# Low halves of queries and keys in a row, other tiles for scores, values and expert products, ten more products of zeros

## The chip, the cores and the metric

One Trainium2 chip, all 8 cores, one launch. Each core works on 2 of the 16 batch items and the cores exchange nothing. The metric is the device time in microseconds of the slowest core.

## What is computed

The input x (16 items, 256 tokens, 128 features) is normalised per token. The result is x plus two branches on the normalised xn:

```
xn   = layernorm(x)
attn = einsum(q, k) * decay / sqrt(8)          # 16 heads of 8, decay lower triangular
y    = einsum(attn, v)
yn   = (y - mean) / sqrt(var + eps) * gn_weight + gn_bias   # mean, var over tokens and a head
z    = xn                                       # second branch, two rounds
for _ in range(2):
    zn      = rmsnorm(z, norm_w)
    combine = top 2 of 4 groups, the better of 2 experts in each   # weights per token, 8 experts
    h       = silu(einsum(zn, w1))              # 8 experts, hidden 256
    z       = z + sum over experts of combine * einsum(h, w2)
out  = x + yn @ W_o.T + z
```

Everything is float32.

## The kernel before

A core has 512 tokens in four tiles of 128, two for each item. The script of each engine is written out by hand; they meet only in semaphores, and each engine keeps its program order.

There are two rounds (r = 0, 1), one for each round of the second branch. A round has 16 steps (s = 0 to 15), one for each of K = 16 hidden tiles (8 experts, two tiles of 128 each). A step on TensorE is an "up": three products of 512 columns that multiply high and low halves of the weights and of zn (`expert_up`, lines 428 to 430; the first two steps are cut in halves of 256 columns, `half_up`). ScalarE puts Silu on it (`hidden`, line 649). For tile k it needs `up[k % 2]` free, so up k waits for hidden tile k - 2. An expert's "down" is eight products of 128 columns, two for each token tile, in the trace 16 matmul rows of lines 456 and 458 (`expert_down`); VectorE then weighs its four token tiles by the combine weights and adds them (`weigh`, line 780). The experts 6 and 7 come in `ending`, in an order of their own, after step 15.

All other work hangs on these steps. The tables `PE_AT`, `ACT_AT`, `DVE_AT` and `POOL_AT` say at which (round, step) an engine does it, after its own work of the step; within a step the order is that of the function `others`: on TensorE logits, down, project, keys_values, state, score, values, head_mean, output; on VectorE router parts, low halves of weights, weighing, parts, keys, state, masks, moments, attention. The entries of `down`, `score` and `values` are positions in lists: the second six of `down` are round 1, the second eight of `score` are the second item. The names this document uses:

- In the head, TensorE multiplies WARM products of zeros (line 586) until the first tiles of zn are there, transposes them (line 398), multiplies FILL = 4 more (line 590) and transposes the second two. ScalarE makes the high half zhi (line 627), VectorE the low half zlo (line 749).
- Attention: x_transpose (line 404), xT on ScalarE (line 654), `ret_proj` (line 500) projects queries (m = 0) and keys (m = 1) into the banks `score[0]` and `score[1]`. ScalarE writes the high half of each (`ret_parts_high`, line 659), VectorE the low half (`ret_parts_low`, line 878) and from the queries q1, two products (line 883). SyncE waits for both high and both low halves, stores them to DRAM in three DMAs (line 355), waits for them, and loads them back in another arrangement in five (lines 363 and 366, tiles qblk and kstack). Then it does the second item.
- `ret_score` (line 530) makes one of eight score tiles of an item. It waits for the loads at n = 0, and for the mask of score n - 2. `ret_mask` (line 902) multiplies with the decay on VectorE. `ret_av` (lines 540 and 543) makes values and adds the state; `ret_stats` (line 908) on VectorE and `group_moments` on GpSimd (lines 994 to 1001) make moments, `ret_head_mean` (line 555) means them, ScalarE copies (line 674), `group_affine` on GpSimd (lines 1008 to 1019) makes scale and bias, ScalarE applies them (`ret_norm`, line 678, tile ynT), `ret_out` (line 560) is the output product and `ret_add` (line 915) adds it into total. total is started by GpSimd (line 985) after the combine weights of round 1.
- Between the rounds: `ending`, weighings, sums of squares (lines 634 and 757), 1/rms on GpSimd (line 980), zn (line 763), and the transposes of round 1, with the values of the first item beside them.

In `ret_score`, the waits are these:

```python
if n == 0:
    pe.wait_ge(s_stack[b], 16 * (GH + 1))
...
wait(pe, s_A, b * TB * G + n - 1)
```

And SyncE's store begins with these:

```python
sp.wait_ge(s_parts_hi, 2)
sp.wait_ge(s_parts_lo, 2)
```

Of the kernel before, what the change touches and what calls it, by code (L numbers as in the profile page):

```python
# [19 lines left out]
ALU = mybir.AluOpType  # L20
# [4 lines left out]
P = 128  # L25
B, T, D = 16, 256, 128
BC = B // CORES
ITEM = BC * T
TI = ITEM // P
TB = T // P  # L30
# [12 lines left out]
K = E * FC  # L43
# [2 lines left out]
RMS_EPS = 1e-6  # L46
TOPK_EPS = 1e-9

WARM = 24
FILL = 4  # L50
LAST = E - 1
WHOLE = E - 2
# [11 lines left out]
    "keys_values": ((0, 4), (0, 5)),  # L64
    "state": ((0, 6), (0, 7)),
    "down": ((0, 6), (0, 7), (0, 9), (0, 11), (0, 13), (0, 15),
             (1, 8), (1, 9), (1, 11), (1, 12), (1, 13), (1, 15)),
    "score": ((0, 11), (0, 11), (0, 12), (0, 12), (0, 13), (0, 13), (0, 14), (0, 14),
              (0, K + 1), (0, K + 1), (1, 4), (1, 4), (1, 9), (1, 9), (1, 11), (1, 11)),
    "values": ((0, K), (0, K), (1, 12), (1, 12)),  # L70
    "head_mean": ((1, 3), (1, 14)),
    "output": ((1, 7), (1, 15)),
}
ACT_AT = {
    "w1_high": (None, (0, 1), (0, 3), (0, 5)),
    "tanh": ((0, 2), (1, 2)),
    "parts": ((0, 2), (0, 3)),
    "values": ((0, 4), (0, 5)),
    "mean": ((1, 3), (1, 14)),
    "norm": ((1, 5), (1, 15)),  # L80
}
DVE_AT = {
    "router": ((0, 0, 0, 0, 0, 0, 2, 2, 2, 3, 3, 3, 3, 3, 3),
               (0, 0, 0, 0, 0, 0, 2, 2, 2, 2, 2, 2, 3, 3, 3)),
    "w1_low": (None, (0, 1), (0, 3), (0, 5)),
    "parts": ((0, 2), (0, 4)),
    "keys": ((0, 4), (0, 5)),
    "state": ((0, 6), (0, 7)),
    "moments": ((0, K + 1), (1, 12)),
    "attention": ((1, 8), (1, 15)),  # L90
}
POOL_AT = {
    "moments": ((0, K + 1), (1, 12)),
    "total": (1, 4),
    "affine": ((1, 3), (1, 14)),
}


# [88 lines left out]
def program(nc, x, head, w_proj, w1, w2, tail, decay, out):  # L187
    qk_dram = nc.dram_tensor("query_key_parts", (BC, GH, DH, COPIES, G, 2, T), F32, kind="Internal").ap()

    with ExitStack() as ctx:  # L190
        def sb(name, shape, dt=F32):
            return ctx.enter_context(nc.sbuf_tensor(name, shape, dt))

        def bank(name):
            return ctx.enter_context(nc.psum_tensor(name, [P, 512], F32))

        def sem(name):
            return ctx.enter_context(nc.semaphore(name))
# [7 lines left out]
        def tail_of(name):  # L206
            return tl[:, TAIL[name][0]:TAIL[name][1]]
# [17 lines left out]
        zn = sb("zn", [P, TI, D])  # L225
# [21 lines left out]
        parts = sb("parts", [P, 4, ITEM], F32R)  # L247
        kstack = sb("kstack", [ROWS, BC, G, T], F32R)
        qblk = sb("qblk", [ROWS, GH, BC, G, T], F32R)
        q1 = sb("q1", [P, BC, P])  # L250
# [14 lines left out]
        score = [bank(f"score{n}") for n in range(2)]  # L265
# [26 lines left out]
        s_zn = sem("s_zn")  # L292
# [53 lines left out]
        def _(sp):  # L346
# [37 lines left out]
            for n, _, tiles in halves():  # L384
                sp.wait_ge(s_acc, acc_of(1, LAST, tiles[-1]))
                sp.dma_start(out.rearrange("(b p t) d -> b p (t d)", b=BC, t=TB)[n],
                             total[:, tiles[0]:tiles[-1] + 1, :].rearrange("p t d -> p (t d)")).then_inc(s_out, 16)
# [3 lines left out]
        def _(pe):  # L391
# [192 lines left out]
            pe.wait_ge(s_zeros, 1)  # L584
            for _ in range(WARM):
                pe.matmul(up[0][:, 0:T], zeros[:, 0:P], zeros[:], start=True, stop=True)  # L586
# [132 lines left out]
        def _(dve):  # L719
            def layernorm():  # L720
                dve.wait_ge(s_x, 16)
                for n, _, tiles in halves():
                    both = slice(tiles[0], tiles[-1] + 1)
                    for t in tiles:
                        dve.bn_stats(stats[:, t, :], xin[:, t, :]).then_inc(s_stats, 1)
                    for t in tiles:
                        dve.wait_ge(s_stats, t + 1)
                        dve.bn_aggr(mv[:, t, :], stats[:, t, :]).then_inc(s_mv, 1)
                    dve.wait_ge(s_mv, tiles[-1] + 1)
                    dve.tensor_scalar(ab[:, 0, both], mv[:, both, 1], 1.0 + RMS_EPS, RMS_EPS * LN_EPS, ALU.mult,  # L730
                                      ALU.add).then_inc(s_ab, 1)
                dve.tensor_scalar(ab[:, 1, :], mv[:, :, 1], LN_EPS, None, ALU.add).then_inc(s_ab, 1)

            def layernorm_apply(dst, row, powers, tiles, done):

                dve.wait_ge(s_ln_pow, powers)
                for t in tiles:
                    dve.tensor_scalar(dst[:, t, :], xin[:, t, :], mv[:, t, 0:1], scales[:, row, t:t + 1],
                                      ALU.subtract, ALU.mult).then_inc(done, 1)

            def weights_low(g):
                dve.wait_ge(s_w1hi[g], 1)
                cols = slice(g * WG, (g + 1) * WG)
                dve.tensor_tensor(w1lo[:, cols, :], w1nat[:, cols, :], w1hi[:, cols, :].bitcast(F32), ALU.subtract)\
                    .then_inc(s_w1lo[g], 1)
# [130 lines left out]
            def ret_parts_low(m):  # L876
                dve.wait_ge(s_parts_hi, m + 1)
                dve.tensor_tensor(parts[:, 3 * m, :], score[m][:, :], parts[:, 1 + m, :].bitcast(F32), ALU.subtract)\
                    .then_inc(s_parts_lo, 1)
                if m == 0:  # L880
                    dve.wait_ge(s_tail, 16)
                    for b in range(BC):
                        dve.tensor_tensor(q1[:, b, :], score[m][:, b * T + P:(b + 1) * T], tail_of("qdecay"), ALU.mult)\
                            .then_inc(s_q1, 1)

            def ret_k0(b):
# [31 lines left out]
            def others(r, s):  # L918
                if r == 1 and s == 0:
                    logits_sum(r)  # L920
                for part in due(DVE_AT["router"][r], s):
                    router(r, part)
                for g in due(DVE_AT["w1_low"], (r, s)):
                    weights_low(g)
                for n in due(PE_AT["down"], (r, s)):
                    for t in range(TI):
                        weigh(*divmod(n, WHOLE), t)
                for m in due(DVE_AT["parts"], (r, s)):
                    ret_parts_low(m)
                for b in due(DVE_AT["keys"], (r, s)):  # L930
                    ret_k0(b)
                for b in due(DVE_AT["state"], (r, s)):
                    ret_state(b)
                for n in due(PE_AT["score"], (r, s)):
                    ret_mask(*divmod(n, TB * G))
                for b in due(DVE_AT["moments"], (r, s)):
                    ret_stats(b)
                for b in due(DVE_AT["attention"], (r, s)):
                    ret_add(b, last_before((r, s)))
# [5 lines left out]
            dve.memset(qblk[:, 2, 1].rearrange("p g n -> p (g n)").bitcast(F32), 0.0).then_inc(s_zero_q, 1)  # L945
            layernorm()
            layernorm_apply(zn, 0, 1, range(TB), s_zn)
            weights_low(0)
            layernorm_apply(zn, 0, 2, range(TB, TI), s_zn)
            dve.wait_ge(s_router_hi, 1)  # L950
            dve.tensor_tensor(router_w[:, NR:], head_of("router"), router_w[:, 0:NR].bitcast(F32), ALU.subtract)\
                .then_inc(s_router_lo, 1)
# [138 lines left out]
```

## Time and profile before

| | us |
|---|---|
| median of 2 runs | 94.28 (93.35 to 95.21) |
| the profiled execution, slowest core, its own time | 94.26 |
| its span on core 5, first to last instruction | 92.7 |
| spans of the eight cores | 89.1 to 92.7 |
| TensorE busy on core 5 | 79.4 (86%) |
| VectorE busy | 52.8 (57%) |
| ScalarE busy | 32.0 (35%) |
| GpSimd busy | 15.6 (17%) |

The span is what the trace shows; the execution's own time is 1.56 us more. Busy time is summed by engine. A matmul is shown from its start until its result is out, so neighbours in the timeline overlap; what a product costs in a row is the distance between two starts. The number in brackets behind a row is the idle time of its engine before it, with what ended it. All rows are of core 5, the last to end, where no other core is named.

### The profile page before, as it was taken

The numbers are of one execution on the slowest core, as the hardware profiler recorded it, in microseconds if no ns is written. First come the engines' busy times: TensorE is split into PE (matmuls) and PEld (weight loads), VectorE is DVE, ScalarE is ACT, GpSimd is POOL, SyncE is SP. The second block draws the span as 40 slices with busy tenths as digits, with TensorE's granted clock in tenths as the row PEclk, the third lists the DMA queues.
The fourth block names the chain that finished last, engine by engine and source line by source line (L and its number), as shares of the span: only waits on it lengthen the run. The fifth ranks groups of instructions, "written<-read, shape, count | busy, mean of one in ns | idle before, by whom it ended". The sixth has DMA issues, their size and how long they took to land.

```text
span 92.7 us, 2031 instructions; the slowest of 8 cores (89.1 to 92.7 us)
## 1 busy us (share of the span) xinstructions
PE 79.4 (86%) x596; PEld 68.2 (74%) x596; DVE 52.8 (57%) x183; ACT 32.0 (35%) x67; POOL 15.6 (17%) x38
## 2 busy tenths in 40 slices
PE   2974998999999909995999899997999999993980
PEld 3963994589989805892998669756998987992970
DVE  3949656978553145529388628774169574044370
ACT  3940349895241402112203224846225010253000
POOL 6938200000000000000003303355000000433000
PEclk9998599999999997599999999999999999999999
DMA  1899998100904593254000000000000000000011
GB/s 10 271 143 302 338 335 297 42 0 11 333 7 109 103 358 109 85 98 156 11 0 0 7 0 0 0 0 0 0 7 4 0 0 0 7 4 0 0 57 57
DMA packets 5594, 7.55 MB, mean 81 GB/s; under 512 B 464, under 2 KB 4176, under 8 KB 5456
## 3 DMA queue, kind: packets, MB, share of 16 engines
q1 hardware_dynamic: 5440, 7.34, 27.1%
q10 hardware_dynamic: 144, 0.09, 0.7%
q8 instruction: 5, 0.08, 0.3%
q14 instruction: 5, 0.04, 0.2%
HBM read 5.59 MB, written 1.84 MB: 80 GB/s over the span
## 4 chain that ended last, share of the span: by engine, by line
PE 51%; DMA 13%; issue 9%; DVE 8%; ACT 6%; SPq 5%; POOL 4%; DVEq 1%; POOLq 0%; ACTq 0%
PE down L456 7%; PE down L458 7%; DMA kstack<-query_key_parts 5%; DMA xin<-x 5%; PE up L428 4%; PE score L530 4%; PE up L430 4%; PE up L429 4%; SPq L363 3%; PE yy L543 3%; DVE z_more L780 3%; DMA query_key_parts<-parts 3%; PE score L500 2%; PE up L444 2%; ACT ynT L678 2%
## 5 line engine op out<-in xcount | busy, mean ns | idle before, releaser
L649 ACT ACTIVATE hf<-up 128x512 f32<-128x512 f32 x32 | 18.8, 598 | 36.7 <-PE up L430 33.7
L456 PE MATMUL down<-w2nat,hf 128*128 128x128 f32 x112 | 21.8, 277 | 0.0
L458 PE MATMUL down<-w2nat,hf 128*128 128x128 f32 x112 | 21.7, 275 | 0.0
L456 PEld LDWEIGHTS down<-w2nat,hf 128*128 128x128 f32 x112 | 18.2, 194 | 1.2
L458 PEld LDWEIGHTS down<-w2nat,hf 128*128 128x128 f32 x112 | 17.1, 194 | 0.0
L780 DVE SCALAR_TENSOR_TENSOR total<-down,combine_tok,total 128x128 f32<-128x128 f32 x28 | 8.2, 345 | 10.9 <-PE down L458 10.7
L780 DVE SCALAR_TENSOR_TENSOR z_more<-down,combine_tok,z_more 128x128 f32<-128x128 f32 x28 | 8.0, 345 | 10.4 <-PE down L458 10.3
L428 PE MATMUL up<-zhi,w1hi 128*128 128x512 f32 x28 | 12.9, 462 | 0.3
L902 DVE TENSOR_TENSOR A<-score,decay_sb 128x512 f32<-128x512 f32 x16 | 10.3, 684 | 2.5 <-PE score L530 2.3
L430 PE MATMUL up<-zlo,w1hi 128*128 128x512 f32 x28 | 11.5, 410 | 0.0
L429 PE MATMUL up<-zhi,w1lo 128*128 128x512 f32 x28 | 11.3, 402 | 0.0
L530 PE MATMUL score<-qblk,kstack 96*128 96x512 f32 x16 | 6.5, 476 | 3.6 <-DMA kstack<-query_key_parts 2.6
L980 POOL TENSOR_TENSOR rstd<-ms,hd 128x2 f32<-128x2 f32 x2 | 1.5, 749 | 40.7 <-DVE squares_dve L757 40.7
L428 PEld LDWEIGHTS up<-zhi,w1hi 128*128 128x128 f32 x28 | 5.4, 195 | 2.4 <-issue 1.9
L530 PEld LDWEIGHTS score<-qblk,kstack 96*128 96x128 f32 x16 | 2.8, 201 | 5.4 <-issue 5.2
L430 PEld LDWEIGHTS up<-zlo,w1hi 128*128 128x128 f32 x28 | 5.4, 193 | 1.3
L429 PEld LDWEIGHTS up<-zhi,w1lo 128*128 128x128 f32 x28 | 5.5, 195 | 0.8 <-issue 0.2
L586 PE MATMUL up<-zeros 128*128 128x256 f32 x24 | 4.6, 373 | 1.6 <-DVE zeros L942 1.6
L586 PEld LDWEIGHTS up<-zeros 128*128 128x128 f32 x24 | 4.5, 284 | 1.6 <-issue 1.6
L543 PE MATMUL yy<-A,vpad 128*32 128x128 f32 x128 | 4.3, 276 | 0.0
L994 POOL TENSOR_TENSOR gsq<-gst 128x1 f32<-128x1 f32 x2 | 0.4, 193 | 20.2 <-DVE gst L908 20.2
L543 PEld LDWEIGHTS yy<-A,vpad 128*32 128x32 f32 x128 | 3.2, 109 | 0.5
(141 smaller groups left out, 111.9 us busy)
## 6 DMA issues: line engine op xcount, KB each, us to landing
query_key_parts<-parts SPq DMA_DIRECT2D x6, 256.0 KB, 3.6
w1nat<-w SPq DMA_DIRECT2D x4, 256.0 KB, 5.9
w2nat<-w SPq DMA_DIRECT2D x4, 256.0 KB, 8.0
decay_sb<-decay SPq DMA_DIRECT2D x1, 1024.0 KB, 10.3
qblk<-query_key_parts SPq DMA_DIRECT2D x8, 96.0 KB
kstack<-query_key_parts SPq DMA_DIRECT2D x2, 384.0 KB
xin<-x SPq DMA_DIRECT2D x1, 256.0 KB, 4.6
wproj<-w_proj SPq DMA_DIRECT2D x1, 256.0 KB, 6.4
```

The source lines that it names most:

```text
L363: sp.dma_start(qblk[HROWS * h:HROWS * (h + 1), h, b].bitcast(F32), qk_dram[b, h, :, :, :, 0].rearrange("d c g n -> (d c) g n"))\
L428: pe.matmul(o, w1hi[:, k, :], zhi[:], start=True, stop=False)
L429: pe.matmul(o, w1lo[:, k, :], zhi[:], start=False, stop=False)
L430: pe.matmul(o, w1hi[:, k, :], zlo[:], start=False, stop=True).then_inc(s_up, 1)
L456: pe.matmul(o[:, toks], hf[:, FC * e, toks], w2nat[:, FC * e, :], start=True, stop=False, skip_group_check=True)
L458: return pe.matmul(o[:, toks], hf[:, FC * e + 1, toks], w2nat[:, FC * e + 1, :], start=False, stop=True, skip_group_check=True)
L530: pe.matmul(score[n % 2][:, :], kstack[:, b, g, toks], qblk[:, :, b, g, toks], start=True, stop=True)\
L543: mm = pe.matmul(yy[32 * g:32 * g + 32, t * P:(t + 1) * P], vpad[:, b, t, g, h, :, :].rearrange("p a d -> p (a d)"), A[:, t, g, h, :], sta ...
L586: pe.matmul(up[0][:, 0:T], zeros[:, 0:P], zeros[:], start=True, stop=True)
L649: act.activation(hf[:, k, :], up[n % 2][:, :], ACT.Silu).then_inc(s_h, 1)
L780: dve.scalar_tensor_tensor(out=dst, in0=src, scalar=combine[:, e // PG, e % PG, t:t + 1], in1=dst, op0=ALU.mult, op1=ALU.add).then_inc(s_a ...
L902: dve.tensor_tensor(A[:, t, g].rearrange("p h q -> p (h q)"), score[n % 2][:, :], decay_sb[:, g, :], ALU.mult).then_inc(s_A, 1)
```

## The change

- WARM goes from 24 to 34: ten more products of zeros ahead of the first transposes.
- On VectorE in the head, tiles 2 and 3 of zn come ahead of the low half of the first weights.
- The low half of keys is made at step (0, 2), right behind that of queries, and no longer at (0, 4). The two q1 products come behind it.
- Scores of the first item: pairs at steps 10, 12, 14 and 15 of round 0, in place of 11, 12, 13 and 14. Of the second item: the pairs of round 1 at 4, 7 and 8, in place of 4, 9 and 11; its first pair stays between the rounds.
- The downs of round 1 at 7, 8, 10, 11, 13 and 15, in place of 8, 9, 11, 12, 13 and 15.
- The values of the second item at (1, 10), in place of (1, 12), with the moments; its head mean, mean and affine at (1, 12), in place of (1, 14); its norm at (1, 14) in place of (1, 15).
- For the first item the norm is at (1, 6), in place of (1, 5), and the output product at (1, 8), in place of (1, 7). `ret_add` of the first item stays at (1, 8) but now has expert 1 weighed ahead of it.

```diff
--- before.py
+++ after.py
@@ -46,7 +46,7 @@
 RMS_EPS = 1e-6
 TOPK_EPS = 1e-9
 
-WARM = 24
+WARM = 34
 FILL = 4
 LAST = E - 1
 WHOLE = E - 2
@@ -64,35 +64,35 @@
     "keys_values": ((0, 4), (0, 5)),
     "state": ((0, 6), (0, 7)),
     "down": ((0, 6), (0, 7), (0, 9), (0, 11), (0, 13), (0, 15),
-             (1, 8), (1, 9), (1, 11), (1, 12), (1, 13), (1, 15)),
-    "score": ((0, 11), (0, 11), (0, 12), (0, 12), (0, 13), (0, 13), (0, 14), (0, 14),
-              (0, K + 1), (0, K + 1), (1, 4), (1, 4), (1, 9), (1, 9), (1, 11), (1, 11)),
-    "values": ((0, K), (0, K), (1, 12), (1, 12)),
-    "head_mean": ((1, 3), (1, 14)),
-    "output": ((1, 7), (1, 15)),
+             (1, 7), (1, 8), (1, 10), (1, 11), (1, 13), (1, 15)),
+    "score": ((0, 10), (0, 10), (0, 12), (0, 12), (0, 14), (0, 14), (0, 15), (0, 15),
+              (0, K + 1), (0, K + 1), (1, 4), (1, 4), (1, 7), (1, 7), (1, 8), (1, 8)),
+    "values": ((0, K), (0, K), (1, 10), (1, 10)),
+    "head_mean": ((1, 3), (1, 12)),
+    "output": ((1, 8), (1, 15)),
 }
 ACT_AT = {
     "w1_high": (None, (0, 1), (0, 3), (0, 5)),
     "tanh": ((0, 2), (1, 2)),
     "parts": ((0, 2), (0, 3)),
     "values": ((0, 4), (0, 5)),
-    "mean": ((1, 3), (1, 14)),
-    "norm": ((1, 5), (1, 15)),
+    "mean": ((1, 3), (1, 12)),
+    "norm": ((1, 6), (1, 14)),
 }
 DVE_AT = {
     "router": ((0, 0, 0, 0, 0, 0, 2, 2, 2, 3, 3, 3, 3, 3, 3),
                (0, 0, 0, 0, 0, 0, 2, 2, 2, 2, 2, 2, 3, 3, 3)),
     "w1_low": (None, (0, 1), (0, 3), (0, 5)),
-    "parts": ((0, 2), (0, 4)),
+    "parts": ((0, 2), (0, 2)),
     "keys": ((0, 4), (0, 5)),
     "state": ((0, 6), (0, 7)),
-    "moments": ((0, K + 1), (1, 12)),
+    "moments": ((0, K + 1), (1, 10)),
     "attention": ((1, 8), (1, 15)),
 }
 POOL_AT = {
-    "moments": ((0, K + 1), (1, 12)),
+    "moments": ((0, K + 1), (1, 10)),
     "total": (1, 4),
-    "affine": ((1, 3), (1, 14)),
+    "affine": ((1, 3), (1, 12)),
 }
 
 
@@ -877,10 +877,10 @@
                 dve.wait_ge(s_parts_hi, m + 1)
                 dve.tensor_tensor(parts[:, 3 * m, :], score[m][:, :], parts[:, 1 + m, :].bitcast(F32), ALU.subtract)\
                     .then_inc(s_parts_lo, 1)
-                if m == 0:
+                if m == 1:
                     dve.wait_ge(s_tail, 16)
                     for b in range(BC):
-                        dve.tensor_tensor(q1[:, b, :], score[m][:, b * T + P:(b + 1) * T], tail_of("qdecay"), ALU.mult)\
+                        dve.tensor_tensor(q1[:, b, :], score[0][:, b * T + P:(b + 1) * T], tail_of("qdecay"), ALU.mult)\
                             .then_inc(s_q1, 1)
 
             def ret_k0(b):
@@ -945,8 +945,8 @@
             dve.memset(qblk[:, 2, 1].rearrange("p g n -> p (g n)").bitcast(F32), 0.0).then_inc(s_zero_q, 1)
             layernorm()
             layernorm_apply(zn, 0, 1, range(TB), s_zn)
+            layernorm_apply(zn, 0, 2, range(TB, TI), s_zn)
             weights_low(0)
-            layernorm_apply(zn, 0, 2, range(TB, TI), s_zn)
             dve.wait_ge(s_router_hi, 1)
             dve.tensor_tensor(router_w[:, NR:], head_of("router"), router_w[:, 0:NR].bitcast(F32), ALU.subtract)\
                 .then_inc(s_router_lo, 1)
```

## Rows read from the trace of the kernel before

**Rows 1.** Span and mean granted TensorE clock of two cores.
```profile
core 3: 89.1 us, clock 1.000
...
core 5: 92.7 us, clock 0.963
```

**Rows 2.** Page of core 5: clock in tenths, 40 slices of the span.
```profile
PEclk9998599999999997599999999999999999999999
```

**Rows 3.** Timeline of TensorE, core 5: start, length, work [idle before <-releaser].
```profile
1.64 4.63 PE L586 MATMUL up<-zeros 128*128 128x256 f32 x24 [1.64 <-DVE zeros L942]
...
8.29 0.70 PE L398 MATMUL mix<-hd,zn 128*128 128x128 f32 x2 [2.02 <-DVE zn L738]
...
14.80 1.10 PE L500 MATMUL score<-xT,wproj 128*128 128x512 f32 x2 [0.31 <-ACT xT L654]
...
34.81 0.70 PE L530 MATMUL score<-qblk,kstack 96*128 96x512 f32 x2 [2.57 <-DMA kstack<-query_key_parts]
...
42.96 1.07 PE L530 MATMUL score<-qblk,kstack 96*128 96x512 f32 x2 [0.87 <-DVE A L902]
...
51.44 0.49 PE L398 MATMUL mix<-hd,zn 128*128 128x128 f32 x2 [0.34 <-DVE zn L763]
...
63.34 0.68 PE L560 MATMUL mix<-wproj,ynT 128*128 128x128 f32 x4 [0.60 <-ACT ynT L678]
...
85.79 0.68 PE L560 MATMUL mix<-wproj,ynT 128*128 128x128 f32 x4 [1.66 <-ACT ynT L678]
```

**Rows 4.** Timeline of TensorE, core 3.
```profile
1.65 5.46 PE L586 MATMUL up<-zeros 128*128 128x256 f32 x24 [1.65 <-DVE zeros L942]
...
7.20 0.70 PE L398 MATMUL mix<-hd,zn 128*128 128x128 f32 x2
...
13.19 0.67 PE L500 MATMUL score<-xT,wproj 128*128 128x512 f32 x1 [0.30 <-ACT xT L654]
...
32.34 0.70 PE L530 MATMUL score<-qblk,kstack 96*128 96x512 f32 x2 [1.69 <-DMA kstack<-query_key_parts]
...
47.91 0.49 PE L398 MATMUL mix<-hd,zn 128*128 128x128 f32 x2 [0.34 <-DVE zn L763]
```

**Rows 5.** Timelines of VectorE and ScalarE, core 5, up to 22 us.
```profile
8.92 0.60 DVE L738 TENSOR_SCALAR zn<-xin,mv,scales 128x128 f32<-128x128 f32 x2
...
17.95 0.68 DVE L878 TENSOR_TENSOR parts<-score,parts 128x512 fp32r<-128x512 f32 x1
...
21.13 0.68 DVE L878 TENSOR_TENSOR parts<-score,parts 128x512 fp32r<-128x512 f32 x1
...
17.70 0.59 ACT L659 ACTIVATE parts<-score 128x512 fp32r<-128x512 f32 x1
```

**Rows 6.** Timeline of SyncE's DMA issues, core 5.
```profile
21.89 2.00 SPq L355 DMA_DIRECT2D query_key_parts<-parts  x3
```

**Rows 7.** Timeline of VectorE, core 5, last part of round 0.
```profile
42.14 2.70 DVE L902 TENSOR_TENSOR A<-score,decay_sb 128x512 f32<-128x512 f32 x4
...
46.69 1.65 DVE L780 SCALAR_TENSOR_TENSOR z_more<-down,combine_tok,z_more 128x128 f32<-128x128 f32 x6 [1.86 <-PE down L458]
```

**Rows 8.** Chain that ended last, core 5: start, length, work.
```profile
72.64 0.46 PE score L530 x2
...
73.11 0.24 PE up L428
...
73.82 0.22 PE down L456 x2
...
75.60 1.01 PE yy L543 x32
```

**Rows 9.** Timelines of GpSimd, VectorE and TensorE, core 5, round 1.
```profile
62.57 1.18 POOL L985 TENSOR_TENSOR total<-z_more,xin 128x512 f32<-128x512 f32 x1 [0.28 <-DVE combine_tok L874]
...
78.25 0.43 DVE L908 BATCH_NORM_STATS2 gst<-yy 128x6 f32<-128x256 f32 x1 [1.27 <-PE yy L543]
...
81.26 0.28 PE L555 MATMUL mix<-ghm,tl 128*128 128x2 f32 x2
```

## The prediction

> **What bounds the kernel now.** I read the spans of the cores first, then TensorE's idle time, then what ended it. The profiled core is core 5, the last to end: span 92.7 us at a mean granted clock of 0.963, while core 3 does the same work in 89.1 us at 1.000 [rows 1]. The clock row has two dips, one in the fourth and fifth of 40 slices of 2.3 us (near 9 to 12 us) and one in the sixteenth and seventeenth (35 to 39 us) [rows 2]. A clock of 0.963 over 92.7 us is 3.4 us of full-speed work not done, so each of the two dips takes about 1.7 us from TensorE.
>
> In the timeline of TensorE the numbers in brackets are its waits. There are six worth a name on core 5 [rows 3]: 2.02 us for the first normalised rows, 0.31 for xT, 2.57 for the stacked keys and queries at 34.81, 0.87 for a masked score at 42.96, 0.60 for the first normalised attention output at 63.34 and 1.66 for the second at 85.79. Otherwise matmuls stand end to end. The kernel is bound by TensorE in program order, and time is to be had only from these waits and from the clock. Everything is on one queue, so a wait delays all that is behind it.
>
> **The head: ten more products of zeros, and a swap on VectorE.** On core 5 the 24 products end at 6.27 (1.64 + 4.63) and the first transposes start at 8.29 [rows 3, 4]. Ten more at full clock add 1.2 us (a product of 256 columns is half of one of 512, and three of those take 0.71 [rows 8]); they end by 7.5, still 0.8 before the rows are there, so on this core they delay nothing. The idle gap falls from 2.0 to 0.8 us. Core 3 has almost no gap between zeros (to 7.11) and transposes (7.20), and there the clock never falls [rows 1, 4]. I take it that core 5 then keeps its clock too. The price of its dip is the time from first transposes to the first projection: 6.51 us on core 5 (8.29 to 14.80), 5.99 on core 3 (7.20 to 13.19), so 0.5 us [rows 3, 4]. On core 3 the 24 products took 5.46 us, 0.22 each, twice as long as that; there ten more end 1.2 to 2.2 us later, and the transposes with them. That core has 3.6 us to spare against core 5.
>
> The last two tiles of zn move ahead of the low half of the first weights. They start at 8.92 now, behind an operation of 0.6 us [rows 5]; the second transposes, zhi and zlo follow them one by one, so the second half of the first two experts can start earlier by 0 to 0.6 us. The low half of the weights ends later by as much, yet the zlo of the first half is the last in that queue either way. The four products of zeros between the transposes take part of it. I take 0.4.
>
> **The low halves in a row.** Now the low half of queries ends at 18.6 and that of keys starts only at 21.13, at tile 4, behind eight steps of the router and a block of weights; ScalarE has had the high half of keys since 18.30 (17.70 + 0.60) [rows 5]. In a row the second starts at 18.55 and ends at 19.2 in place of 21.8. SyncE starts the first store at 21.89 [rows 6], right behind it, so at 19.3: 2.6 us earlier. From there to the first score (34.81) are 12.9 us of stores, loads and their landings; nothing in the change touches them. The first score can then start at 32.2. The two q1 products and the router's steps come up to 0.7 later, one operation of 0.68; up to the first weighing VectorE has the same operations to do as before, in another order, so I cost this at nothing. It would cost that 0.7 at most if the low half of w1 or the combine weights were waited for.
>
> But the first two scores also move, from tile 11 to tile 10. An up and a down now stand behind them and no longer ahead, so TensorE comes to the score 2.5 us earlier (0.71 + 1.78 [rows 8]), and the data comes 2.6 earlier. The wait stays at about 2.5 us, ahead of other work. The earlier transfer gains nothing at that place, and its absence would cost its whole 2.6 us. The clock falls again after it, as near 37 us now.
>
> What is gained is behind it. I count from the first score S to the first transposes of round 1. On core 3, at full clock, this is 15.57 us (32.34 to 47.91); on core 5, with the dip, 16.63 (34.81 to 51.44) [rows 3, 4]. The units are: two scores 0.47, an up 0.71, an expert's down 1.78 [rows 8]. New order from S: scores, 11, down, 12, scores, 13, down, 14, scores, 15, down. That is 3 x 0.47 + 5 x 0.71 + 3 x 1.78 = 10.3 us. Each pair of scores has at least an up and a down or two masks' time (0.68 each [rows 7]) behind the pair before, so the 0.87 wait and the smaller ones beside it should go. After the last full down, VectorE has four weighings, two masks which it did earlier before, two and two weighings, a square sum, four weighings: 12 x 0.27 + 2 x 0.60 + 0.35 + 0.3 to start, 5.1 to 5.2 us; a weighing in a row costs 0.27 (1.65 for six) [rows 7]. The transposes start about 0.8 after the last weighing. So S + 10.3 + 5.2 + 0.8 = S + 16.3, and S is 2.6 + its place earlier. Against core 3: S - 2.6 + 16.3 = S + 13.7, a gain of 1.9. VectorE, not TensorE, ends this stretch; that costs 0.4 of what TensorE alone would gain. The dip costs core 5 only 1.06 today (16.63 - 15.57), since it covers waits on masks; without these waits it costs up to the whole 1.7. So core 5 gains 1.3 us (1.9 less 0.6), with 0.3 and 1.9 as ends.
>
> **Round 1.** The output product of the first item goes to tile 8, with the downs of experts 0 and 1 at 7 and 8: TensorE ended up 7 at 62.7 (63.34 - 0.60) and gets to the output after two downs, four scores and an up, near 67.9; the normalised output, ready just ahead of 63.34, has long been there, and hidden tile 6 is no longer queued behind it on ScalarE. The 0.60 us and some 0.2 of start-up go. The experts' sum must have its start tile from GpSimd before the first weighing; GpSimd writes it from 62.57 to 63.75 [rows 9], while the first down of the new order ends at 64.5 (62.7 + 1.78): 0.7 us to spare. If not, VectorE waits, TensorE only two experts later.
>
> For the second item: values move from tile 12 to 10, the head mean from 14 to 12. Between the values and the head mean stand up 11, a down and up 12, 3.2 us; the statistics to the head mean took at most 3.0 (78.25 to 81.26) [rows 9]. Behind the head mean stand 13, a down, 14, 15 and a down, 3 x 0.71 + 2 x 1.78 = 5.7 us; from head mean to output now takes 4.53 (81.26 to 85.79) [rows 3, 9]. So the 1.66 us wait goes, with 1.2 us of cover. With idle starts and the small gap ahead of the values this is 1.66 + 0.60 + 0.2 to 0.7; I take 2.8, with 2.2 and 3.0 as ends. Next late is TensorE itself: its products run without a gap to the end.
>
> **The sum.** 0.5 + 0.4 + 1.3 + 2.8 = 5.0 us. Core 5: 92.7 - 5.0 = 87.7. The profiled execution took 94.26 us, 1.56 more than the span, and stands at the median of the runs (94.28): 87.7 + 1.6 = 89.3 us.
>
> **Rivals.** (a) The wait at tile 10 is followed by no dip. Core 3 has waited 1.69 us for the keys without one, core 5 2.57 with one [rows 1, 3, 4]. Which core gets it is a matter of small differences. Then 1.7 less: 87.6.
> (b) The ten products overshoot on the core that ends last. On core 5 the rows are late because x landed late; on a core where the first 24 all run at 0.22 us and x comes early the delay is 1.2 to 2.2 us, and no dip is saved there. With 0.5 lost and 0.9 added the time is 90.7. For it speaks core 3's 5.46 us; against it, that such a core has its rows earlier.
> (c) The store does not move as said: ScalarE's high half of keys is done only 0.25 us before VectorE wants it, and any delay there, or a slower landing, goes straight into the wait at tile 10. If the keys land where they land now, the wait is 5.2 us and the time 89.3 + 2.6 = 91.9.
> (d) Slower: the clock. TensorE now gets pauses of 1.7 us and more; closed, its load is denser, and the granted clock, at full behind 42 us today [rows 2], could fall. One dip costs up to 1.7 us, so from three further ones the gain is gone, and with four the time is 89.3 + 6.8 = 96.1. For it: nothing in the rows; the clock falls here behind pauses, not behind dense work.
> The Trainium skill (TensorE: Matmul & The Clock Gate, Part 1) does tell of such a fall: a peak-current limit gives a whole die 13/16 of the clock once three of its cores run dense matmuls. Eight cores do so here and their rows stay at full clock, so the trace disagrees. By that rule some 50 us of matmuls would take 3/13 more, an estimate of 11 us, and the change would end near 101 us.
>
> **How the numbers follow.** Forecast 0.55 (88.3 to 90.3), (a) 0.14, (b) 0.20, (c) 0.08, (d) 0.03. The range takes in (a) and (b) and leaves out (d) and most of (c): 87.3 to 91.4. Two per cent, about what a measurement of this kernel can tell from no change, is 1.9 us: under 92.4 lie the forecast, (a), (b) and some of (c), 0.92; within 2% the rest of (c), 0.05; slower is (d), 0.03.
>
> **What would show it.** TensorE's timeline: no dip near 10 us on late cores; first score 12.1 to 12.9 us behind a store at about 19; a wait there still of 1.7 to 2.6 us and the dip behind it; no wait at the scores of tile 14, at either output product; VectorE weighing up to the transposes of round 1. I am wrong if the wait for the keys is over 3 us or gone, if transposes in the head wait for zeros on the last core, or if an output product still waits.

## The result and the profile after

The changed kernel takes 91.92 us (median of 11 runs, 91.40 to 92.23), the kernel before 94.37 beside it. The ratio is 0.980 with a 95% interval of 0.974 to 0.985: some 2% faster, where 89.3 us, 5% faster, was forecast. The time lies outside the stated range of 87.3 to 91.4. In some executions the cores of a die, or of both, show a lower granted clock than the others and end later; the ratios are taken from executions without it.

Spans and clock of three cores, and the clock row of the page of core 7, now the last to end:

```profile
core 0: 87.6 us, clock 0.976
...
core 3: 87.5 us, clock 1.000
...
core 7: 90.5 us, clock 0.962
...
PEclk9999999999999955599999999999999999999999
```

The dip near 10 us is gone from this core. The one in the middle is three slices long where it had two [rows 2]; 0.962 of 90.5 us is 3.4 us of full speed not granted, two dips' worth, now in one piece. Core 3, without one, ends at 87.5.

The timeline of TensorE on core 7 answers to rows 3:

```profile
1.64 7.01 PE L586 MATMUL up<-zeros 128*128 128x256 f32 x34 [1.64 <-DVE zeros L942]
...
8.49 0.38 PE L398 MATMUL mix<-hd,zn 128*128 128x128 f32 x2
...
13.87 1.10 PE L500 MATMUL score<-xT,wproj 128*128 128x512 f32 x2 [0.27 <-ACT xT L654]
...
32.67 1.19 PE L530 MATMUL score<-qblk,kstack 96*128 96x512 f32 x2 [3.81 <-DMA kstack<-query_key_parts]
...
33.66 0.63 PE L428 MATMUL up<-zhi,w1hi 128*128 128x512 f32 x1
...
42.77 0.63 PE L530 MATMUL score<-qblk,kstack 96*128 96x512 f32 x2
...
52.05 0.50 PE L398 MATMUL mix<-hd,zn 128*128 128x128 f32 x2 [0.74 <-DVE zn L763]
...
68.40 0.61 PE L560 MATMUL mix<-wproj,ynT 128*128 128x128 f32 x4
...
77.82 0.28 PE L555 MATMUL mix<-ghm,tl 128*128 128x2 f32 x2
...
83.70 0.61 PE L560 MATMUL mix<-wproj,ynT 128*128 128x128 f32 x4
```

Both waits at the output products (0.60 and 1.66 us) are gone, and so is the 0.87 at the masks (the scores of tile 14 start at 42.77 without one). The transposes in the head start at 8.49 without a wait, since the zeros still run until 8.65 (1.64 + 7.01). The wait for the keys is longer: 3.81 us in place of 2.57, and behind it the products run slower (the first of up 11 takes 0.63 us where 0.39 to 0.48 is usual). VectorE on the same core, against rows 5:

```profile
6.58 0.60 DVE L738 TENSOR_SCALAR zn<-xin,mv,scales 128x128 f32<-128x128 f32 x2
...
7.59 0.60 DVE L738 TENSOR_SCALAR zn<-xin,mv,scales 128x128 f32<-128x128 f32 x2 [0.41 <-POOL scales L1034]
...
8.11 0.68 DVE L744 TENSOR_TENSOR w1lo<-w1nat,w1hi 128x512 fp32r<-128x512 f32 x1
...
17.05 1.28 DVE L878 TENSOR_TENSOR parts<-score,parts 128x512 fp32r<-128x512 f32 x2
```

The two low halves stand in a row, end at 18.33, and SyncE is there at once. But the second pair of zn tiles waits 0.41 us for GpSimd, and the low half of w1, now behind it, with it. SyncE, against rows 6, and pieces of the chain that ended last:

```profile
18.40 2.70 SPq L355 DMA_DIRECT2D query_key_parts<-parts  x3
...
23.80 3.35 SPq L363 DMA_DIRECT2D qblk<-query_key_parts  x4
...
27.19 0.61 SPq L366 DMA_DIRECT2D kstack<-query_key_parts  x1
```

```profile
1.64 7.01 PE up L586 x34
...
19.15 0.59 SPq L355
...
19.79 3.89 DMA query_key_parts<-parts
...
27.19 5.10 DMA kstack<-query_key_parts
```

The store of the queries and keys takes 2.70 us to issue, in place of 2.00, and the first load starts 5.40 us behind it, in place of 4.24 (26.13, by the chain of core 5 before). Store to first score is 14.27 us; before it was 12.92.

The table is worked out from the timelines of TensorE and SyncE, as means over the eight cores of the one profiled execution of each kernel (the kernels are described below); the median is of all executions, and the ratio is to the kernel before as it ran beside each (medians 94.25 to 94.73). "First score" is where the first score of the first item starts, "transposes" the first of round 1, "out" the issue of the first output.

| kernel | median us | ratio to before, 95% | first projection | store | store to first score | wait for the keys | first score to transposes | transposes to out | last core |
|---|---|---|---|---|---|---|---|---|---|
| before | 94.37 | 1 | 13.67 | 20.76 | 12.62 | 2.25 | 16.55 | 37.43 | 92.7 |
| changed | 91.92 | 0.974 to 0.985 | 13.75 | 18.29 | 13.64 | 3.17 | 18.53 | 35.09 | 90.5 |
| r1_only | 91.06 | 0.957 to 0.979 | 13.66 | 20.75 | 12.69 | 2.33 | 16.49 | 35.10 | 89.7 |
| row_only | 92.37 | 0.979 to 0.996 | 13.59 | 18.10 | 13.63 | 0.72 | 15.71 | 37.44 | 89.5 |
| scores11 | 87.58 | 0.920 to 0.945 | 13.75 | 18.29 | 13.40 | 0.44 | 15.06 | 35.09 | 86.1 |
| filled10 | 89.10 | 0.938 to 0.952 | 13.60 | 18.14 | 13.43 | 0.59 | 16.62 | 35.13 | 88.1 |
| warm24 | 92.65 | 0.972 to 0.993 | 14.02 | 18.55 | 13.58 | 3.11 | 18.49 | 35.10 | 91.0 |
| store_held | 91.81 | 0.960 to 0.984 | 13.76 | 18.29 | 13.57 | 3.08 | 17.66 | 35.10 | 89.4 |
| no_swap11 | 88.05 | none | 13.75 | 18.29 | 13.54 | 0.59 | 14.98 | 35.10 | 86.0 |
| split11 | 87.54 | 0.920 to 0.937 | 13.73 | 18.26 | 13.21 | 0.31 | 15.21 | 35.10 | 85.6 |
| spread11 | 88.13 | 0.936 to 0.944 | 13.67 | 18.21 | 13.72 | 0.77 | 15.70 | 35.10 | 86.8 |

As means the change gives: head 0.1 later, store 2.6 earlier behind the projection, transfer 1.0 longer, first score to transposes 2.0 longer, round 1 and the tail 2.8 shorter (2.34 of it up to the first output, the rest behind it). That is 2.3 us, and the mean span fell by 2.2 (91.2 to 88.9).

### The profile page after: what moved, and what is told of

Same layout as the page of the kernel before. It is cut to its first block, busy times and chain, and to the rows that moved or that the text cites. A ratio compares the mean times of both kernels' runs of the same rounds, so it can differ in the third digit from the quotient of the medians.

```text
span 90.5 us, 2050 instructions; the slowest of 8 cores (87.5 to 90.5 us)
## 1 busy us (share of the span) xinstructions
PE 80.6 (89%) x606; PEld 70.7 (78%) x606; DVE 52.3 (58%) x183; ACT 31.7 (35%) x67; POOL 15.4 (17%) x38
## 4 chain that ended last, share of the span: by engine, by line
PE 65%; DMA 10%; DVE 7%; issue 7%; SPq 5%; ACT 3%; DVEq 1%; ACTq 0%
PE down L458 11%; PE down L456 11%; PE up L586 8%; PE up L428 6%; DMA kstack<-query_key_parts 6%; PE up L430 5%; PE up L429 5%; DMA query_key_parts<-parts 4%; PE score L530 4%; SPq L363 4%; PE yy L543 3%; DVE total L780 2%; PE up L444 2%; PE up L450 2%; SPq L355 1%
## 5 line engine op out<-in xcount | busy, mean ns | idle before, releaser
L458 PE MATMUL down<-w2nat,hf 128*128 128x128 f32 x112 | 22.6, 285 | 0.0
L456 PE MATMUL down<-w2nat,hf 128*128 128x128 f32 x112 | 22.6, 285 | 0.0
L456 PEld LDWEIGHTS down<-w2nat,hf 128*128 128x128 f32 x112 | 19.0, 201 | 1.2
L458 PEld LDWEIGHTS down<-w2nat,hf 128*128 128x128 f32 x112 | 18.0, 202 | 0.0
L530 PE MATMUL score<-qblk,kstack 96*128 96x512 f32 x16 | 5.9, 452 | 3.8 <-DMA kstack<-query_key_parts 3.8
L586 PE MATMUL up<-zeros 128*128 128x256 f32 x34 | 7.0, 396 | 1.6 <-DVE zeros L942 1.6
L586 PEld LDWEIGHTS up<-zeros 128*128 128x128 f32 x34 | 6.8, 309 | 1.6 <-issue 1.6
L1029 POOL MEMSET qblk<- 96x4096 f32 x1 | 3.5, 3508 | 0.4 <-POOLq L1046 0.4
```

Source lines behind the costliest of these rows:

```text
L456: pe.matmul(o[:, toks], hf[:, FC * e, toks], w2nat[:, FC * e, :], start=True, stop=False, skip_group_check=True)
L458: return pe.matmul(o[:, toks], hf[:, FC * e + 1, toks], w2nat[:, FC * e + 1, :], start=False, stop=True, skip_group_check=True)
L530: pe.matmul(score[n % 2][:, :], kstack[:, b, g, toks], qblk[:, :, b, g, toks], start=True, stop=True)\
```

## The experiments

**The round 1 part alone.** r1_only is the kernel before with the new tables of round 1:

```diff
-             (1, 8), (1, 9), (1, 11), (1, 12), (1, 13), (1, 15)),
+             (1, 7), (1, 8), (1, 10), (1, 11), (1, 13), (1, 15)),
-              ..., (1, 4), (1, 4), (1, 9), (1, 9), (1, 11), (1, 11)),
+              ..., (1, 4), (1, 4), (1, 7), (1, 7), (1, 8), (1, 8)),
```

and so for values, head mean, output, mean, norm, moments and affine.

> The kernel before with the tables of round 1 alone changed (second item's scores, downs, values, moments, head mean, output, the first item's norm and output). By the working of the forecast both waits at the output products go and the stretch from the transposes of round 1 to the end is 2.8 us shorter: 91.5 us. If the missing time of the full change had been lost here, the time would stay over 93.

91.06 us, a ratio of 0.968. TensorE on core 3 of it, at the two output products:

```profile
67.61 0.61 PE L560 MATMUL mix<-wproj,ynT 128*128 128x128 f32 x4
...
82.92 0.61 PE L560 MATMUL mix<-wproj,ynT 128*128 128x128 f32 x4
```

No wait stands at either. This part alone is as fast as the whole change or faster: the rest of the change, together, gives nothing.

**The low halves in a row alone.** row_only is the kernel before with this:

```diff
-    "parts": ((0, 2), (0, 4)),
+    "parts": ((0, 2), (0, 2)),
-                if m == 0:
+                if m == 1:
```

> The kernel before with the low halves of queries and keys in a row and nothing else: scores stay at tiles 11 to 14. The store starts 2.6 us earlier, the transfer takes 1.0 longer, TensorE comes when it came: the wait for the keys falls from 2.25 to 0.7 us as a mean, no dip follows, and the stretch from first score to transposes is 15.6 us. So 1.6 us of wait and 1.0 to 1.6 of clock: 91.7 to 92.3 from 94.5. If an earlier transfer is worth nothing by itself, 94.5.

92.37 us, a ratio of 0.987. TensorE on core 0, one of the two last:

```profile
32.69 0.70 PE L530 MATMUL score<-qblk,kstack 96*128 96x512 f32 x2 [1.28 <-DMA kstack<-query_key_parts]
...
39.77 1.07 PE L530 MATMUL score<-qblk,kstack 96*128 96x512 f32 x2 [0.88 <-DVE A L902]
...
48.26 0.52 PE L398 MATMUL mix<-hd,zn 128*128 128x128 f32 x2 [0.35 <-DVE zn L763]
```

The wait is 1.28 us here, 0.72 as a mean, no core's mean clock is below 0.998 in this execution (in each of the other three one or two cores fell to between 0.963 and 0.981), and first score to transposes is the 15.57 of core 3 before [rows 4]. The 0.87 wait on masks is there still. So an earlier transfer is worth something where the scores stay: 1.2 us by the ratio (0.4 to 2.0 by its interval), 2.2 by the two medians (94.56 and 92.37).

**The place of the first scores.** scores11 is the changed kernel with

```diff
-    "score": ((0, 10), (0, 10), (0, 12),
+    "score": ((0, 11), (0, 11), (0, 12),
```

> The changed kernel with its first pair of scores at tile 11 again. Theory of the wait: TensorE comes 2.5 us later to a transfer that lands when it does now, so the wait for the keys falls from 2.4 to 3.9 us to about 0 to 1.4, no core dips for two stretches, and the slowest core gains 2.5 plus up to 3 of clock less what masks make late: 88 us. Rival, the place does not matter because the same work is only moved across the wait and the clock dips anyway: 92.

87.58 us, as the expectation by the wait has it. TensorE on core 0, its last, and the clock row:

```profile
32.80 0.70 PE L530 MATMUL score<-qblk,kstack 96*128 96x512 f32 x2 [0.81 <-DMA kstack<-query_key_parts]
...
47.65 0.49 PE L398 MATMUL mix<-hd,zn 128*128 128x128 f32 x2 [0.74 <-DVE zn L763]
...
PEclk9999999999999999999999999999999999999999
```

One pair of scores one tile later is worth 4.3 us (91.92 to 87.58). The wait falls by 2.7 us as a mean, the clock stays up on every core. First score to transposes is 3.5 us shorter, 2.5 of it since up 11 and a down no longer stand in it. Without these two, the 16.63 us of a core with no dip would be 14.1, so 0.9 of the 15.06 are new waits, on masks.

**The clock apart from the wait.** filled10 is the changed kernel with 20 products of zeros ahead of the first score, into a bank that is free there:

```diff
+                        for _ in range(20):
+                            pe.matmul(score[0][:, 0:T], zeros[:, 0:P], zeros[:], start=True, stop=True)
                     pe.wait_ge(s_stack[b], 16 * (GH + 1))
```

(The waits for the low halves and q1, long over by then, now stand ahead of the zeros.)

> The changed kernel, scores at tile 10, with 20 more products of zeros ahead of the first score: 2.1 us of work in a wait of 2.4 to 3.9 us. If the dips of the clock behind the wait are what the last core pays, the first score starts when it did, no dip follows, first score to transposes is 16.6 on all cores in place of 18.2 to 19.6, and the time is 92 less 2.9, 89 to 89.5. If the loss is the wait alone it stays at 91.9.

89.10 us. Core 2, its last, and the clock row:

```profile
28.66 2.55 PE L526 MATMUL score<-zeros 128*128 128x256 f32 x20
...
32.91 0.70 PE L532 MATMUL score<-qblk,kstack 96*128 96x512 f32 x2 [1.69 <-DMA kstack<-query_key_parts]
...
PEclk9999999999999999999999999999999999999999
```

TensorE still gets its keys at the same place and time (2.55 us of zeros and 1.69 of waiting here; store to first score is 13.43 us as a mean), and nothing useful was moved. What went is the dip: no core of any of its four executions has a mean clock below 0.997, and it takes 16.62 us from first score to transposes on average, 16.58 to 16.66 on every core, where the changed kernel has 16.63 to 19.58. So of the 4.3 us between tile 10 and tile 11, 2.8 are clock and 1.5 the wait itself less the new waits on masks (3.3 and 1.2 if one goes by the ratios).

**The low half of keys at tile 4 again**, in the changed kernel, with the q1 products behind the queries again:

```diff
-    "parts": ((0, 2), (0, 2)),
+    "parts": ((0, 2), (0, 4)),
```

> The changed kernel with the low half of keys back at tile 4. The store starts 2.6 us later, and if its landing then takes the 12.6 us of the kernel before in place of 13.6, the first score comes only 1.6 us later: a wait of 4 to 5 us at tile 10, two dips on every core, 93.5 us. If the longer landing belongs to something else than the store's early start, it stays at 13.6 and the time is 94.5.

98.39 us, 6.5 above the changed kernel, where the expectation has 93.5 or 94.5. The excess is on cores whose clock fell in round 1. One of them, a core of the other die, and the clock row of the first:

```profile
core 3: 95.9 us, clock 0.876
...
core 5: 91.8 us, clock 0.963
...
PEclk9999999999999958988888888888888888888888
```

Cores 4 to 7 end at 89.4 to 91.8; with the 1.55 us outside the span that is 93.4, and the first expectation. The wait is 4.87 us as a mean, with one or two dips on every core; from the store to the first score it takes 12.77, to the loads 4.3. So the longer transfer does belong to the early store. The run of eights in the clock row of core 3 is a level that the changed kernel shows nowhere: the granted clock is 0.81 from 50 us to 90, on cores 2 and 3 alone, and from the transposes of round 1 to the first output they take 39.7 us where the other six take 35.1. All six executions of this kernel have at least two cores with a mean clock below 0.88. The Trainium skill tells of such a level (TensorE: Matmul & The Clock Gate, Part 1): a whole die at 13/16 of the clock once three of its cores run dense matmuls. The level agrees with this run's 0.81. That the whole die takes it does not, as cores 0 and 1 stayed at means of 0.962 and 0.963; in another execution of the same kernel all four cores of the die were at 0.858 to 0.877.

**What makes the early store slow.** The profile lists instruction fetches as DMA on two queues of their own, q8 and q14. In the kernel before one of each starts ahead of the store, and in the changed kernel both fall beside it. The DMA queues between the issue of the store and that of the first load, core 5 before (21.89 to 26.13 us):

```profile
q1 hardware_dynamic: 816, 0.79, 52.9%
```

and, beside the same 816 packets of the store, core 7 of the changed kernel (18.40 to 23.80 us), with fetches of 16 and of 8 KB:

```profile
q8 instruction: 1, 0.02, 1.5%
q14 instruction: 1, 0.01, 1.2%
```

zeros68 puts the same zeros in as 68 products of 128 columns, to move TensorE's place in its program, and with it the fetch of 16 KB, by 68 instructions (34 products and 34 weight loads):

```diff
-WARM = 34
+WARM = 68
-                pe.matmul(up[0][:, 0:T], zeros[:, 0:P], zeros[:], start=True, stop=True)
+                pe.matmul(up[0][:, 0:P], zeros[:, 0:P], zeros[:, 0:P], start=True, stop=True)
```

> The changed kernel with 68 products of zeros of 128 columns in place of 34 of 256: about the same time in the head, but TensorE's queue is 34 products and weight loads longer. Theory: the first item's store takes 5.3 us in place of 4.3 up to its loads because an instruction fetch of 16 KB falls into it, which belongs to TensorE's place in its program; 68 instructions more move this fetch ahead of the store, store to loads is 4.3 again, the wait for the keys 2.2 in place of 3.2 us, and the time about 91. Rival: the slow store is of another engine's making or of the early hour; then it stays at 5.2 to 5.4 and the time at 92.

101.36 us, for another reason than the one tried. Core 1, and below it the DMA of this core between the issues of store and load (27.65 to 32.88 us, in 40 slices of 0.13):

```profile
1.64 14.74 PE L586 MATMUL up<-zeros 128*128 128x128 f32 x68 [1.64 <-DVE zeros L942]
...
18.12 0.41 PE L447 MATMUL up<-zhi,w1lo 128*128 128x256 f32 x1
...
18.33 0.41 PE L450 MATMUL up<-zlo,w1hi 128*128 128x256 f32 x1
...
27.65 2.00 SPq L355 DMA_DIRECT2D query_key_parts<-parts  x3
...
32.88 3.36 SPq L363 DMA_DIRECT2D qblk<-query_key_parts  x4
```

```profile
GB/s 0 0 0 0 0 0 0 0 0 8 219 345 337 329 352 360 337 337 329 337 360 353 345 384 337 321 321 188 55 0 16 23 23 23 23 16 0 0 0 0
q14 instruction: 1, 0.01, 1.1%
```

The 68 products took 14.7 us, 0.22 each, as long as products of twice the columns in the slow start of the changed kernel, and the 256-column products behind them start 0.21 apart, where it is 0.12 on core 3 of the changed kernel: TensorE was at half pace in all that time, though the profile shows a granted clock of 1.00 there. The first projection is 9 us later as a mean (22.77).

Of the question it answers this. The fetch of 16 KB now lies ahead of the store, and the issue of the store took 2.00 to 2.04 us again on all cores: this fetch makes the issue slow. Store to loads is still 5.2 us, and the rows above say why. Nearly all of the store is done 3.8 us behind its start, as in the kernel before; then a trickle of 16 to 23 GB/s goes on for 0.9 us. The fetch of 8 KB was not moved. It starts 3.0 to 3.1 us behind the store's start on all eight cores, as in the changed kernel, and on core 1 the last packet of the store lands 0.7 us behind its end. In the kernel before, in r1_only and in keys_at_4 no fetch starts between store and loads on any of the 24 cores, and the loads follow the store by 4.2 to 4.5 us on all of them. So both fetches delay the early store. That is read from the traces; no run moves the second fetch alone.

**Whether the second item's store takes the first item's bandwidth.** store_held:

```diff
+                if b == 1:
+                    sp.wait_ge(s_stack[0], 16 * (GH + 1))
                 store_parts(b)
```

> The changed kernel with the second item's store held until the first item's queries and keys have landed. If that store takes bandwidth from the keys' load, the 5.0 us from the issue of the keys' load to the first score fall by 1 or more, and the wait with them: 90.5 to 91. If not, 5.0 stays, and the time stays at 92.

91.81 us, no difference. From the issue of the keys' load to the first score it is 4.8 us as a mean, 5.0 in the changed kernel.

**Whether SyncE's issue of the loads is the limit.** split11 is scores11 with two of the first item's four query loads issued by ScalarE:

```diff
-                for h in range(GH):
+                for h in range(GH // 2 if b == 0 else GH):
...
+                if (r, s) == (0, 7):
+                    load_queries()
```

> The kernel with the first scores at tile 11 and two of the four query loads of the first item issued on ScalarE's queue. SyncE takes 3.4 us to issue four; two of them take 1.7, so the load of keys starts and lands 1.7 us earlier if SyncE's issue is what it waits for, the wait (0.44 us as a mean over cores, 1.15 on the latest) is gone, and the time is 87.0 to 87.4. If bandwidth is the limit, the landing moves by less than 0.5 and the time stays at 87.6.

87.54 us, the same as scores11. Core 3, its last: SyncE's issues, ScalarE's, and the first score:

```profile
23.79 1.76 SPq L363 DMA_DIRECT2D qblk<-query_key_parts  x2
...
25.59 0.61 SPq L366 DMA_DIRECT2D kstack<-query_key_parts  x1
...
23.80 2.18 ACTq L685 DMA_DIRECT2D qblk<-query_key_parts  x2
...
32.30 0.70 PE L530 MATMUL score<-qblk,kstack 96*128 96x512 f32 x2 [0.90 <-DMA kstack<-query_key_parts]
```

The keys' load is issued 1.6 us earlier (1.80 behind the first load in place of 3.40), and its landing takes 1.2 us longer: issue to first score goes from 4.8 to 6.0. SyncE's issue of them is not the limit; what the landing waits for in its place these runs do not separate.

**The ten zeros and the swap in the head.** warm24 is the changed kernel with

```diff
-WARM = 34
+WARM = 24
```

> The changed kernel with 24 products of zeros. If the ten more gain nothing on the last core, as the equal means of the first projection suggest (13.7 and 13.8 us), the time stays at 92 within 0.5. By the forecast's half microsecond of clock in the head it is 92.4 to 92.7. If the zeros overshoot on the core that ends last it is faster, 91.3.

92.65 us, 0.7 slower, within the intervals. Core 3 of it:

```profile
1.64 5.30 PE L586 MATMUL up<-zeros 128*128 128x256 f32 x24 [1.64 <-DVE zeros L942]
...
7.83 0.56 PE L398 MATMUL mix<-hd,zn 128*128 128x128 f32 x2 [0.89 <-DVE zn L738]
...
16.20 1.39 PE L500 MATMUL score<-xT,wproj 128*128 128x512 f32 x2
...
PEclk9999755799999995799999999999999999999999
```

The clock fell near 10 us and stayed down for six: 8.4 us from transposes to first projection, where it is 6.0. Another core paid 0.7. In the profiled executions 6 of 40 cores with 24 zeros had such a dip, and none of 64 with 34. warm24_11 has the same line in the kernel with scores at tile 11:

> The kernel with the first scores at tile 11 and 24 products of zeros. At 24 the clock dips in the head on a core or two of eight (two in the profile with tile 10, by 0.7 and 2.4 us up to the first projection); where nothing else sets cores apart this is what the last core pays: 88.5 to 90. If the ten more zeros are worth nothing, 87.6.

90.01 us, in six executions from 87.19 to 91.92. In the profiled one two cores of eight took 7.1 and 8.4 us to the projection. In five of the six the last core had a mean clock of 0.942 to 0.961, where no core of the twelve executions of scores11, split11 and spread11 was below 0.996. So with the scores at tile 11 the ten zeros do count; how much, this spread does not say. no_swap11 is scores11 with the low half of w1 ahead of tiles 2 and 3 of zn again:

```diff
+            weights_low(0)
             layernorm_apply(zn, 0, 2, range(TB, TI), s_zn)
-            weights_low(0)
```

> The kernel with the first scores at tile 11 and the head's old order on VectorE (low half of w1 ahead of tiles 2 and 3 of zn). By the forecast the swap is worth 0.4 us and this is 0.4 slower, 88.0. By the trace of the changed kernel VectorE stands idle 0.4 us for GpSimd's power in the new order and the low half of w1 comes 1 us later, so the first zlo is later by as much as the second is earlier: then 87.6, no difference, and from first transposes to first projection 6.0 us on cores whose zeros end in time.

88.05 us against 87.58, 87.56 and 87.62 in the profiled executions: no difference that these runs can tell. The swap gives nothing; the wait of 0.41 us for GpSimd, seen above, fits that.

**Singles in place of a pair.** spread11 is scores11 with

```diff
-    "score": ((0, 11), (0, 11), (0, 12), (0, 12),
+    "score": ((0, 11), (0, 11), (0, 12), (0, 13),
```

> The kernel with the first scores at tile 11, then one at 12 and one at 13 in place of two at 12. From first score to transposes it takes 15.06 us now where 16.63 less an up and a down would be 14.14: the 0.9 are waits on masks between the pairs. One score between gives VectorE time: 14.2 to 14.5 us and 87.0. If the stretch is bound at its end by VectorE's weighings and not by these waits, it stays at 15.0 and 87.6.

88.13 us, 0.5 more, within the intervals; but first score to transposes is 15.70 us as a mean, against 15.06. Core 7:

```profile
39.16 0.47 PE L530 MATMUL score<-qblk,kstack 96*128 96x512 f32 x1 [0.90 <-DVE A L902]
```

A wait of 0.90 us on a mask stands at tile 14 again, as in the kernel before: the score at 13 has put its mask behind the weighing of that step. The waits of scores11 at 12 were the lesser ones.

## Why the prediction was wrong

The forecast for the last core was a span of 87.7 us; it is 90.5. By its own steps, the 2.8 us are these.

**"From there to the first score (34.81) are 12.9 us of stores, loads and their landings; nothing in the change touches them."** This step failed. The transfer takes 14.3 us on the last core and 13.6 as a mean, 1.0 more than before. It failed because the transfer was taken as a constant from another place in the program. row_only and keys_at_4 show that it goes with the store's place: 13.6 with the row, 12.8 without. It is not the second store (store_held). The change does touch it: it moves the store from behind two instruction fetches to beside them, and by the rows of zeros68 the larger one slows its issue and the smaller one its last packets. No run takes both away from an early store, so the size of each share stays open.

**"The wait stays at about 2.5 us" and "it costs up to the whole 1.7" of clock.** The first followed from the step above and missed by the same amount: the wait is 3.8 on the last core. In the second the size of a dip was right and their number wrong. The rule that I drew from the rows, one wait, one dip, came from waits of 1.7 to 2.6 us, and I kept it for the new one; behind 2.8 to 3.8 us three cores get two in a piece, four others, behind 2.4 to 3.9 us, get one, and core 3 with 3.14 none. From first score to transposes the cores of the changed kernel take 16.6 (no dip), 18.3 (one) or 19.4 to 19.6 us (two), against a forecast of 16.3 and 18.0. The kernel ends with its last core: in 11 of 12 executions that core has a mean clock of 0.959 to 0.962, two dips' worth. On core 7 this is 1.4 us, beside the 1.4 of the transfer: 1.1 for the second dip and 0.3 for the order.

**The head, 0.5 and 0.4.** On the last core the first projection came 0.9 earlier, as forecast, but by luck: x landed 1.2 us earlier there than on core 5 before. The ten zeros held this core back. Its first rows of zn start at 6.58, and where TensorE waits for such rows it follows their start by 0.5 us (7.56 and 8.05 on core 2), so it could have gone on near 7.1; behind the zeros it went on at 8.49, and the chain that ended last begins with them. The stretch to the projection is 5.4 us there in place of 6.0, so the loss is some 0.8 us, an estimate from these rows. As a mean the transposes start 0.3 later and the projection did not move (13.67 to 13.75). The dip that the ten zeros prevent is real, worth 0.5 to 2.3 us on a core that has it. In the changed kernel, where the dips behind the keys set the last core, warm24 shows no difference; at tile 11 warm24_11 does. The 0.4 of the swap is nil; I had overlooked GpSimd's power, which the second pair of tiles waits for.

**Round 1, 2.8 us,** measured 2.8, in the changed kernel and by itself (mean spans 91.2 and 88.4). The two waits and little more are 2.34 of it; the 0.5 behind the first output stands in no term of the forecast, so that the size fits so well is in part luck. The place of the work was read rightly: both outputs without a wait, the head mean and norm in time (on core 7 the second norm is at 81.98, the output product at 83.70).

```profile
81.98 0.80 ACT L678 ACTIVATE ynT<-yy,gv 128x256 f32<-128x256 f32 x1
```

**The order behind the first score**, without a dip: 16.3 forecast, 16.6 measured on core 3.

**The rivals.** None was it alone. Rival (b), zeros that overshoot on the last core, did happen in the profiled execution, at some 0.8 us, and so did the sign for it, transposes that wait for zeros. Rival (c), a longer wait at tile 10 by a store that is not early, had the right place with another cause: the store was early and its landing late. That its 91.9 us is the measured time is chance: it has the keys land where they did before, and the first score came 2.1 us earlier on the last core. Rival (d), a clock that falls under denser load, did not happen in the changed kernel; its clock falls behind the wait. A clock that falls in round 1 is real all the same: in keys_at_4 it costs two cores 4.6 us each, and no run shows what sets it off there. That the earlier transfer "gains nothing at that place" was right and too mild. The move to tile 10 also took away what the earlier transfer would have gained: row_only is 1.2 to 2.2 us below the kernel before, and with the scores at tile 11 the kernel is at 87.6.

So the better version is scores11, with split11 beside it at 87.5: 4.3 us below the changed kernel, 6.4 to 7 below the one before.

## What to carry to other kernels

When a transfer is made earlier and its first reader is moved forward by the same amount, the wait is only moved, and any miss in the transfer's time is paid in full; leave the reader where it is until the wait is gone. Price an idle stretch of TensorE with the clock that it costs behind it, and for a kernel on eight cores with the worst case of that clock, since the last core ends the time. A duration read at one place of the program holds for that place: look what else the DMA queues carry at the new one, instruction fetches among it.

## What was not expected of the hardware

- 20 products of zeros in a wait of some 3 us are worth 2.8 us, with nothing else changed: 91.9 to 89.1.
- 68 products of zeros of 128 columns in float32r took 14.7 us, 0.22 each, and those behind them ran at half pace (0.21 us apart, under a granted clock shown as 1.00); 34 of 256 columns take 5.6 to 7.0 us and leave full pace behind.
- A store issued 2.6 us earlier takes 1.0 us longer up to its loads (5.3 us in place of 4.3). One instruction fetch of 8 KB beside it, in zeros68, leaves its bulk as fast as before and holds its last few packets back by 0.4 to 1.2 us.
- In keys_at_4 the clock of two cores of a die fell to 0.81 for all of round 1 while the other two stayed at 1.00.
